# Attention and FP4 feed-forward layer on eight cores: raw-token projections, and two head quads that take both query segments in one run

## What was changed

The six runs (RUNS) take the place of eight units for `prob`, `zero`, `pv`, `acc` and `out_T`: quads 2 and 3 run both segments at once, so that one stationary block of keys or values meets up to 256 query columns; where four heads would exceed a PSUM bank, a key tile is made in two pieces. `score`, `max` and `max_T` stay by segment. The tokens are transposed as loaded; the mean is taken out by a product of the weights with a centring matrix (`w_c`), and one over the deviation is multiplied in along the columns, from a `rows` product that broadcasts it (before the projection for chunks 2 and 3, after it for q, 0 and 1). The contraction is 99 rows deep instead of 128, so the ones and the zeroes fill three rows; a DMA copies the ones. ScalarE's queue loads the own tokens, the sync queue all chunks. The constants of the scheduler are others.

```diff
-ONES_BY_VEC = 3
+
+DEPTH = MAX_ROW + 3
...
-WARM_COLS = 3
+WARM_COLS = 2
...
-UNITS = [(s, g) for s in range(SEGS) for g in range(QUADS)]
+
+RUNS = (((0,), 0), ((0,), 1), ((0, 1), 2), ((0, 1), 3), ((1,), 0), ((1,), 1))
+UNITS = [(s, g) for segs, g in RUNS for s in segs]
...
-NORM_ON_ACT = (2, 3)
-
-ACT_LOADS = (1,)
+
+LATE = ('q', 0, 1)
+
+ACT_LOADS = ("q",)
...
+def pieces(segs, kt):
+
+    return ((0, 1),) if QUAD * run_width(segs, kt) <= CHUNK else ((0,), (1,))
...
-BANK_SHARE = {"score": 3, "prob": 5}
+IN_ORDER = {"counts", "ln_stats", "ln_rstd", "rows", "scale", "proj", "rest_1", "part_2", "part_3", "max"}
+
+BANK_SHARE = {"score": 2, "prob": 5}
...
-    if kind == "ones":
-        return [need for c in ACT_LOADS for need in after("load", c, by="act")]
+    if kind == "load" and eng == "sp" and a[0] > 0:
+        return after("load", a[0] - 1, by="sp")
+    if kind == "ones" and eng == "sp":
+        return after("load", CHUNKS - 1, by="sp")
     if kind == "load_wf" and eng == "sp":
         return after("load", CHUNKS - 1, by="sp")
     if kind == "ln_stats":
-
-        return after("load", a[0], extra=LOAD_LATENCY) + (after("ln_norm", SETUPS[block_no(a[0]) - 2])
-                                                         if block_no(a[0]) >= 2 else [])
+        return after("load", a[0], extra=LOAD_LATENCY)
+    if kind == "x_T":
+        return after("load", a[0], extra=LOAD_LATENCY) if eng == "pe" else []
+    if kind == "scale":
+        return after("rows", a[0]) + after("proj" if a[0] in LATE else "x_T", a[0])
+    if kind == "w_c":
+        return after("load_w", extra=LOAD_LATENCY) if eng == "pe" else []
     if kind == "proj_v" and eng == "act":
 
-        return after("part_2", a[0])
-    if kind == "proj" and a[0] == "q" and eng == "pe":
-        return after("x_T", "q") + after("load_w", extra=LOAD_LATENCY)
+        return after("ln_rstd", a[0]) if a[0] in LATE else []
+    if kind in ("proj", "proj_v") and eng == "pe":
+        return after("x_T" if a[0] in LATE else "scale", a[0]) + after("w_c")
...
-PATIENCE = {"pe": 0.1, "act": 0.49, "vec": 0.05, "pool": 0.01, "sp": 0.89, "dma": 0.0}
-
-RANK = {"score": -2.84, "max": -13.01, "ffn": 6.56, "weights": 31.96, "own": 4.35, "setup": (-15.24, -15.75, -14.29, -7.74, -7.50),
-        "proj_v": 36.73, "pv_lag": -0.66}
+PATIENCE = {"pe": 0.02, "act": 0.64, "vec": 0.07, "pool": 0.25, "sp": 0.39, "dma": 0.0}
+
+RANK = {"score": -7.0, "max": -70.12, "ffn": 8.69, "weights": 63.2, "own": 19.74, "setup": (-20.84, -12.57, -15.38, -9.46, -5.55),
+        "proj_v": 35.19, "pv_lag": -3.95}
...
+                    sp.dma_start(KP[MAX_ROW:DEPTH, 1:PAIRS],
+                                 KP[MAX_ROW:DEPTH, 0:1].broadcast_to([DEPTH - MAX_ROW, PAIRS - 1, N])).then_inc(ones_spread, 16)
...
+            nc.gpsimd.memset(QP[MAX_ROW:DEPTH].rearrange("p a h i -> p (a h i)").bitcast(U32), 0).then_inc(qp_cleared, 1)
...
-                    nc.gpsimd.memset(QP[:].rearrange("p a h i -> p (a h i)").bitcast(U32), 0).then_inc(qp_cleared, 1)
...
-                    act.wait_ge(ones_set, 1)
-                    nc.scalar.copy(KP[MAX_ROW:P, ONES_BY_VEC:PAIRS].bitcast(F32),
-                                   KP[MAX_ROW:P, 0:1].bitcast(F32).broadcast_to([P - MAX_ROW, PAIRS - ONES_BY_VEC, N // 2])
-                                   ).then_inc(ones_copied, 1)
...
-                elif kind == "ln_norm":
-                    b = a[0]
-                    n = block_no(b)
-                    act.wait_ge(shift_done, NORM_ON_ACT.index(b) + 1)
-                    for t in range(TILES):
-                        nc.scalar.activation(xn[:, n, t], x_sb[:, b, t], ACT.Identity, bias=shift[:, n, t:t + 1],
-                                             scale=rstd[:, n, t:t + 1]).then_inc(xn_done["act"], 1)
...
+                            act.wait_ge(rstd_done, n + 1)
+                            for t in range(TILES):
+                                scale = rstd[:, n, t:t + 1]
+                                if (c, t) == (0, 0):
+                                    act.wait_ge(rstd_valid_done, 1)
+                                    scale = rstd_valid[:]
+                                last = nc.scalar.activation(V1[:, first + t, :, 0:DH], heads[:, t], ACT.Copy, scale=scale)
...
-                elif kind == "ln_norm":
+                elif kind == "scale":
                     b = a[0]
-                    n = block_no(b)
-                    vec.wait_ge(rstd_done, n + 1)
-                    tokens = x_q[:, :, 0] if b == "q" else x_sb[:, b]
-                    for t in range(block_tiles(b)):
-                        nc.vector.tensor_scalar(xn[:, n, t], tokens[:, t], mean_var[:, n, t, 0:1], rstd[:, n, t:t + 1],
-                                                ALU.subtract, ALU.mult).then_inc(xn_done["vec"], 1)
-                elif kind == "proj":
-
-                    bank = bank_of[step]
-                    vec.wait_ge(shared_filled, filled(step))
-                    vec.wait_ge(scale_set, 4)
-                    nc.vector.tensor_tensor(qk_rest[:, 0].rearrange("p (h i) -> p h i", h=2),
-                                            ps[:, bank, 0:OWN].unsqueeze(1).broadcast_to([P, 2, OWN]),
-                                            head_scale[:].unsqueeze(2).broadcast_to([P, 2, OWN]),
-                                            ALU.mult).then_inc(shared_drained["vec"], 1)
+                    n, w = block_no(b), block_tiles(b) * P
+                    factor = ps[:, bank_of["rows", b], 0:w]
+                    wait_drained(vec, ("proj" if b in LATE else "x_T", b))
+                    vec.wait_ge(shared_filled, filled(("rows", b)))
+                    if b == "q":
+                        vec.wait_ge(scale_set, 4)
+                        for h in range(2):
+                            ins = nc.vector.scalar_tensor_tensor(
+                                out=qk_rest[:, n, h * OWN:(h + 1) * OWN], in0=xn_T[:, n, OWN:2 * OWN], scalar=head_scale[:, h:h + 1],
+                                in1=factor, op0=ALU.mult, op1=ALU.mult)
+                        ins.then_inc(shared_drained["vec"], 1)
+                    else:
+                        data = qk_rest[:, n] if b in LATE else xn_T[:, n]
+                        nc.vector.tensor_tensor(data, data, factor, ALU.mult).then_inc(shared_drained["vec"], 1)
...
-                            mm = pe.matmul(ps[GROUP * h:GROUP * (h + 1), slot, col:col + w], QP[:, 2 * g + k, head, sub * SUB:(sub + 2) * SUB],
-                                           KP[:, 2 * g + k, k0:k0 + w], start=(col == 0), stop=True, skip_group_check=True)
+                            mm = pe.matmul(ps[GROUP * h:GROUP * (h + 1), slot, col:col + w], QP[0:DEPTH, 2 * g + k, head, sub * SUB:(sub + 2) * SUB],
+                                           KP[0:DEPTH, 2 * g + k, k0:k0 + w], start=(col == 0), stop=True, skip_group_check=True)
...
-                    u, kt = a
-                    s, g = UNITS[u]
-                    subs, w = prob_subs(s, kt), 2 * prob_width(s, kt)
-                    if kt == 0:
-
-                        wait_drained(pe, ("max_T", u))
-                    tile = ps[:, take(step), 0:2 * w]
-                    for k in range(2):
+                    r, kt, p = a
+                    segs, g = RUNS[r]
+                    subs, w = run_subs(segs, kt), 2 * run_width(segs, kt)
+                    if kt == 0 and p == 0:
+
+                        for u in run_units(r):
+                            wait_drained(pe, ("max_T", u))
+                    slot = take(step)
+                    for n, k in enumerate(pieces(segs, kt)[p]):
                         for c in range(0, P, GROUP):
-                            mm = pe.matmul(tile[c:c + GROUP, k * w:(k + 1) * w], KP[:, 2 * g + k, kt * P + c:kt * P + c + GROUP],
-                                           QP[:, 2 * g + k, :, subs.start * SUB:subs.stop * SUB],
-                                           start=(k == 0), stop=True, skip_group_check=True)
+                            mm = pe.matmul(ps[c:c + GROUP, slot, n * w:(n + 1) * w], KP[0:DEPTH, 2 * g + k, kt * P + c:kt * P + c + GROUP],
+                                           QP[0:DEPTH, 2 * g + k, :, subs.start * SUB:subs.stop * SUB],
+                                           start=(n == 0), stop=True, skip_group_check=True)
                     mm.then_inc(prob_filled, 1)
                 elif kind == "pv":
-                    u, kt = a
-                    s, g = UNITS[u]
-                    i, n = prob_no["prob", u, kt], prob_width(s, kt)
-                    if on_diagonal(s, kt):
-                        pe.wait_ge(prob_zeroed, zero_no["zero", u, kt] + 1)
+                    r, kt = a
+                    segs, g = RUNS[r]
+                    n, end, parts_of = run_width(segs, kt), P * len(segs), pieces(segs, kt)
+                    last = len(parts_of) - 1
+                    if on_diagonal(segs, kt):
```

(119 more changed lines are left out.)

221 lines of the change are left out of this document (125 added, 96 removed).

## The program it belongs to

```python
x = x + attention(layernorm(x), Wq, Wkv, Wo)      # causal, 2048 tokens of 128
x = x + ffn(layernorm(x), w_gate, w_up, w_down)   # FP4 quantise/dequantise, inner 352
# layernorm(x) = (x - mean) / sqrt(var + 1e-5)
# attention:  sim = (q * dh**-0.5) k^T, masked; e = exp(sim - rowmax); out = e v / (sum e + eps); out @ Wo.T
# ffn: h = silu(fq(x) fq(w_gate)^T) * (fq(x) fq(w_up)^T);  y = fq(h) fq(w_down)^T
# fq: blocks of 16 along the last axis, scaled by max/6, rounded to the FP4 grid
```

## Where the time went without the edit

| what | before |
|---|---|
| time, median of 2 (lowest to highest) | 113.9 us (113.17 to 114.63) |
| profiled execution: its time | 114.42 us |
| its span on the slowest core, 4 | 112.2 us (cores 109.2 to 112.2) |
| instructions in the span | 5328 |
| PE busy (matmul) | 102.1 us, 91%, x2229 |
| PE weight loads | 71.0 us, 63%, x2229 |
| VectorE, ScalarE, GpSimd busy | 86.5, 70.2, 63.2 us |
| share of the chain of waits on PE | 62% |
| granted TensorE clock, every core | 1.000 |

### Profiler output for the unedited kernel

One profiled execution on the slowest core, in us unless ns is written; L12 is line 12 of the kernel. 1 busy time (PEld: TensorE's weight loads), 2 busy tenths in 40 slices (PEclk: granted clock), 3 DMA queues, 4 the chain that ended last, 5 costly groups with the idle time before them and its releaser, 6 DMA issues.

```text
span 112.2 us, 5328 instructions; the slowest of 8 cores (109.2 to 112.2 us)
## 1 busy us (share of the span) xinstructions
PE 102.1 (91%) x2229; PEld 71.0 (63%) x2229; DVE 86.5 (77%) x269; ACT 70.2 (63%) x159; POOL 63.2 (56%) x178
## 2 busy tenths in 40 slices
PE   2969999999999999778999999899899898969986
PEld 1426576365436866557766987779569676737673
DVE  4859999758989888887989997999386101899951
ACT  4970659887306897537689789758679952403030
POOL 7487658795884898534303503412868998135500
PEclk9999999999999999999999999999999999999999
DMA  1995155994571000000000000000000000000001
GB/s 41 203 268 207 50 173 168 245 240 113 158 226 46 6 0 9 6 0 6 6 6 0 6 6 0 6 9 9 0 6 6 0 6 0 6 0 0 0 3 47
DMA packets 5335, 6.41 MB, mean 57 GB/s; under 512 B 640, under 2 KB 4352, under 8 KB 5312
## 3 DMA queue, kind: packets, MB, share of 16 engines
q1 hardware_dynamic: 4736, 4.77, 15.6%
q0 software_dynamic: 288, 0.79, 2.5%
q10 hardware_dynamic: 288, 0.52, 2.0%
HBM read 2.02 MB, written 0.13 MB: 19 GB/s over the span
## 4 chain that ended last, share of the span: by engine, by line
PE 62%; DVE 14%; DMA 6%; POOL 6%; issue 5%; ACT 4%; SPq 1%; ACTq 0%
PE ps L1211 15%; PE ps L1169 14%; PE ps L1190 13%; DMA x_sb<-x_keys 6%; PE ps L1137 4%; PE ps L1175 3%; DVE stats L1046 2%; PE ps L1247 2%; POOL rstd L834 2%; PE ps L1238 2%; DVE xn L1056 2%; PE ps L1243 2%; ACT xn L942 1%; ACT probs L929 1%; PE ps L1268 1%
## 5 line engine op out<-in xcount | busy, mean ns | idle before, releaser
L929 ACT ACTIVATE probs<-ps 128x512 f32<-128x512 f32 (+3 forms) x96 | 39.3, 503 | 9.2 <-PE ps L1190 8.7
L1028 DVE TENSOR_REDUCE part_max<-ps 128x1 f32<-128x512 f32 x64 | 40.0, 682 | 3.3 <-PE ps L1175 2.0
L1211 PE MATMUL ps<-probs,V 128*9 128x128 f32 (+7 forms) x768 | 30.1, 241 | 1.6 <-issue 1.5
L1190 PE MATMUL ps<-QP,KP 128*32 128x256 bf16 (+7 forms) x768 | 29.5, 242 | 0.4 <-issue 0.4
L1169 PE MATMUL ps<-KP,QP 128*32 128x512 bf16 (+1 forms) x320 | 28.4, 360 | 0.0
L1137 PE MATMUL ps<-ident_b 128*128 128x384 bf16 x119 | 23.8, 341 | 2.0 <-POOL ident_b L821 2.0
L1211 PEld LDWEIGHTS ps<-probs,V 128*9 128x9 f32 x768 | 20.3, 90 | 4.9 <-issue 2.8
L852 POOL TENSOR_SCALAR_AFFINE_SELECT probs<-probs 128x64 f32<-128x64 f32 x64 | 15.1, 256 | 12.2 <-ACT probs L929 11.4
L1190 PEld LDWEIGHTS ps<-QP,KP 128*32 128x32 bf16 x768 | 19.0, 96 | 4.4 <-issue 1.6
L1137 PEld LDWEIGHTS ps<-ident_b 128*128 128x128 bf16 x119 | 12.0, 103 | 10.9 <-issue 3.5
L1169 PEld LDWEIGHTS ps<-KP,QP 128*32 128x32 bf16 x320 | 9.7, 95 | 3.9 <-issue 2.1
(11 more groups left out here) (115 smaller groups left out, 150.7 us busy)
## 6 DMA issues: line engine op xcount, KB each, us to landing
KP<-parts SPq DMA_DIRECT2D x19, 128.0 KB, 3.2
x_sb<-x_keys SPq DMA_DIRECT2D x3, 256.0 KB, 6.8
QP<-parts SPq DMA_DIRECT2D x5, 128.0 KB, 2.9
KP<-parts POOLq DMA_DIRECT2D x5, 128.0 KB, 3.3
wgu_in<-w_gate_up SPq DMA_DIRECT2D x1, 384.0 KB, 7.1
wa<-w_attn ACTq DMA_DIRECT2D x1, 256.5 KB, 3.1
x_sb<-x_keys ACTq DMA_DIRECT2D x1, 256.0 KB, 5.1
wd_in<-w_down SPq DMA_DIRECT2D x1, 176.0 KB, 7.4
```

What stands on the lines that cost most here:

```text
L929: nc.scalar.activation(probs[:, i % P_RING, 0:n], ps[:, bank_of[step], 0:n], ACT.Exp).then_inc(prob_done, 1)
L1028: ins = nc.vector.tensor_reduce(part_max[:, u, r, slot:slot + 1], filled_bank, AX_X, ALU.max)
L1190: mm = pe.matmul(tile[c:c + GROUP, k * w:(k + 1) * w], KP[:, 2 * g + k, kt * P + c:kt * P + c + GROUP], QP[:, 2 * g + k, :, subs.start * S ...
L1211: mm = pe.matmul(ps[GROUP * h:GROUP * h + DH + 1, ACC_BANK, P - n:P], V1[:, kt, g * QUAD + h, :], probs[:, i % P_RING, h * n:(h + 1) * n], ...
```

## Measured

The edit cost 2.0% of the run time.

| what | before | after |
|---|---|---|
| time, median | 114.01 us (10 runs) | 116.91 us (11 runs) |
| ratio of the times, 95% interval | | 1.020 (1.015 to 1.026) |
| profiled execution: time, span of its slowest core | 114.42, 112.2 us | 115.49, 113.7 us |
| first score product, median of the eight cores of that execution (range) | 23.7 us (22.9 to 25.0) | 26.8 us (25.4 to 28.4) |
| from the first score to the end of the core, median of eight | 86.3 us | 85.3 us |

What follows compares the result with a forecast made beforehand. The prediction took TensorE's instruction rate, not its columns, to bound the kernel where heads are worked on. Its sum was 113.9 - 3.5 (joined runs) - 1.0 (head) + 0.3 (later first segment) = about 109.7 us, range 106.0 to 113.2 us.

Steps and rivals of the forecast that it cites:

- The head of the kernel: Start of the kernel, up to the first scores: raw-token transposes and fewer filled rows, less added work, gain 1 us.
- The joined runs: Where heads are worked on: joining quads removes 192 of 2229 matmuls with their loads, counted as 3.5 us gained.
- 28.8 ns per matmul: TensorE between 60 and 80 us: time per matmul with its load, giving 5.5 us if issue alone counts.
- VectorE bounds the scores: Score reductions: VectorE busy 9.5 and 9.2 of 10 us, none removed, so its 80 us point hardly moves.
- a way to 113.5 us: Strongest opposing case: joined runs need both segments' maxima, TensorE idles behind VectorE, giving 113.5 us; no separate chance given.
- Only TensorE's backlog behind it shrinks: After VectorE's 80 us point: the work TensorE still has left gets smaller; no separate size given.
- 0.3 us for the later feed-forward layer of segment 0: Segment 0's feed-forward layer starts two units later, counted as a loss of 0.3 us.
- an unchanged tail: End of the kernel: the part after the last unit stays as it was, with no term in the sum.

## Looking back

### Why the prediction was wrong

The main cause of the measured outcome: the changed kernel begins its score products 3.2 us later (median of eight cores, 26.84 against 23.66 us), since its loads and its transfers into the key operand are in a worse order, and it takes only 1.0 us less from there to the end. With the loads put back on their queues and chunk 0's transfers put before chunk 1's, and no other edit, the ratio went from 1.020 to 0.984 (0.971 to 0.998, from two executions).

- **The head of the kernel, from the loads to the first score product, was counted as 1 us of gain, because "transposing raw tokens takes statistics out of that path": this step failed.** The head lost 3.2 us. The prediction looked at which computations left the chain and not at the order in which data arrive. First, the own tokens moved from the front of the sync queue to behind the weights on ScalarE's queue, while four chunks of 256 KB left at once: VectorE began their statistics at 7.4 us instead of 5.0 (medians). The weights are first on ScalarE's queue in both kernels, and yet took 4.2 to 6.6 us from issue to landing on the eight cores instead of 2.8 to 3.8 us. The Trainium skill, "DMA: Bandwidth & Descriptors", section "Issuing engines are not separate DMA queues", says that transfers of all issuing engines run on the same 16 DMA engines and interleave; the later landing of the weights agrees. With the loads alone put back the weights took 2.8 to 3.7 us and the ratio was 1.004.
- Second, a re-tuned constant ranked chunk 1 before chunk 0. Every transfer takes the sync queue about 0.6 us to issue, fourteen of them stood before the first score, and on the slowest core the last landed at 27.8 us. Exchanging the two constants gave 1.004 as well, with the first score at 24.5 us. The diff showed both numbers, and the prediction passed over them.
- **The joined runs were counted as 3.5 us, on the ground that TensorE is held by its number of instructions and not by their columns: right in sign, too large, and the ground was wrong.** In the kernel before, the joined runs alone, with the order behind the head chosen anew, gave about 1.5 us (0.987, 0.981 to 0.994). The prediction read 178 ns for a `pv` product of 16 columns and 273 ns for one of 128 as their cost, but these are durations that overlap. Eight products of 128 columns take TensorE 0.21 us, eight of 256 take 0.44 us and eight of 16 about 0.05 us, so joining wide products saves it next to nothing, and 28.8 ns per matmul was mostly the price of the columns.
- **VectorE bounds the scores: right, and priced too low.** The prediction named VectorE's busy share and that no reduction goes away, but let it stand only as a way to 113.5 us, by idle waits in the joined runs. Reductions that follow each other begin 0.60 us apart, so the 72 take 43 us at the least, and with its other work VectorE is busy for 47.9 of 52.8 us before and 47.5 of 51.0 us after. All that the change could win there was VectorE's idle time. The Trainium skill, "Perfetto Trace Analysis", section "Identifying the Most-Contended Engine", says that TensorE's matmul busy share is a bad measure of the distance to the roofline, its instructions being pipelined; here the share was 9.99 of 10 us with 220 matmuls and 10.00 with 349, and it counted as busy throughout a stretch of 1.00 us in which twelve products began that elsewhere take about 0.6 us.
- **"Only TensorE's backlog behind it shrinks": it did not.** From the last reduction to the last accumulator 15.9 us passed in both. The runs that stand last, quads 0 and 1 of segment 1, are single runs as before; the joined ones lie where VectorE sets the pace.
- **0.3 us for the later feed-forward layer of segment 0, and an unchanged tail: right within what the trace shows.** From the last accumulator to the end it is 18.9 and 19.0 us.
- **The projections from raw tokens themselves** neither cost nor gained an amount that these runs can show: with loads and chunk order mended the ratio is 0.984 (0.971 to 0.998), with the joined runs and the old head 0.987 (0.981 to 0.994). A difference of a point could hide in the first interval. Whether they would gain with an order of their own was not tried.
- **The clock was not in the prediction, and a part of the loss goes with it.** On the slowest core the granted clock fell to 0.77 between 10 and 15 us after TensorE had waited for the weights. A longer filler kept it at 1.00 there and gave 1.019 instead of 1.020, so that fall is not the cause. But on three other cores it fell to between 0.66 and 0.73 around the first scores, after waits of 2.2 to 2.6 us for the late transfers into the key operand (a fourth waited 2.6 us and kept 1.00). These three took 51.0 to 51.4 us from the first reduction to the last, the other five 49.8 us. With chunk 0's transfers first the clock showed 1.00 on every core and each took 49.8 us. How much of the ratio this is was not measured alone.

### What to carry to other kernels

When a diff rewrites the start of a kernel, follow the data first: which transfer is where on which queue, what leaves beside it, and which piece the first product needs. A re-tuned constant can reorder that and outweigh the computation that was saved. The duration of an instruction that overlaps the next is not its cost: read the distance from start to start, here 0.21 us for eight products of 128 columns and 0.44 us for eight of 256, before putting a price on taking instructions away. An engine that shows 10 of 10 us busy is the limit only if the same share could not be shown with less work; count the engine whose work nothing takes away, here 72 reductions that begin 0.60 us apart at best, and look where the saved instructions stand against it.

### What the runs showed of the hardware that was not expected

- The weights, first on their queue in both kernels, landed 2.8 to 3.8 us after issue on the eight cores before and 4.2 to 6.6 us in the changed kernel; with the own tokens back on the sync queue and chunk 1 on ScalarE's they landed after 2.8 to 3.7 us.
- After single waits of TensorE of 2.0 to 2.6 us for KP the granted clock of the 5 us about them was 0.66 to 0.74 on six cores of three kernels, a mix of its two levels, 1.2 and 2.4 GHz; three other cores of these kernels waited 2.2 to 2.6 us and kept 1.00. The six took 51.0 to 51.4 us from the first reduction to the last, the cores of the same kernels without that fall 49.8 us.
- A `pv` product of 256 columns has a mean duration of 379 ns, one of 128 columns 273 ns and one of 16 columns 178 ns, but they begin 55, 27 and about 7 ns apart. Durations make a doubling of the columns look cheap; by the pace it costs the double.
